# Full attention: row maxima split before the turning, four stores of 4 KB per unit, a lead of 11 row pairs

**Profile.** The page is one execution under the profiler, slowest core; times in us unless marked ns, Lnnn a source line. Parts: engine busy times, 40 slices in busy tenths (PEclk is TensorE's granted clock), DMA queues, the critical chain, the costliest instruction groups (busy, mean ns, idle before and its releaser), DMA issues. The chain is left out here.

```text
span 644.4 us, 11253 instructions; the slowest of 8 cores (636.2 to 644.4 us)
## 1 busy us (share of the span) xinstructions
PE 554.9 (86%) x3934; PEld 356.7 (55%) x3934; DVE 449.0 (70%) x1125; ACT 376.2 (58%) x845; POOL 243.9 (38%) x355
## 2 busy tenths in 40 slices
PE   2995699999999999379999957898989999688987
PEld 1642233333333334256777745786867777566877
DVE  4458979999999804658888974354567889765352
ACT  1340068888888885036787765633456677755431
POOL 1008201420003000025677523556545577623655
PEclk9996579999999999799999979898999999898999
DMA  7084763361020061100002103000032000100000
GB/s 203 21 264 101 108 85 132 52 74 60 2 77 8 3 168 34 41 1 1 6 5 103 42 1 83 1 4 1 2 106 41 6 6 6 50 25 5 5 34 33
DMA packets 31756, 32.21 MB, mean 50 GB/s; under 512 B 11962, under 2 KB 26323, under 8 KB 31700
## 3 DMA queue, kind: packets, MB, share of 16 engines
q1 hardware_dynamic: 30850, 30.45, 19.2%
q10 hardware_dynamic: 850, 1.05, 0.6%
HBM read 22.97 MB, written 7.34 MB: 47 GB/s over the span
## 5 line engine op out<-in xcount | busy, mean ns | idle before, releaser
L973 ACT ACTIVATE fa_P<-fa_pS 128x512 f32<-128x512 f32 x256 | 139.3, 597 | 61.6 <-PE fa_pS L870 54.7
L991 DVE TENSOR_REDUCE fa_mx<-fa_pR 128x2 f32<-128x1024 f32 x128 | 154.3, 1224 | 11.0 <-PE fa_pR L840 9.6
L1975 POOL TENSOR_TENSOR la_pn<-la_pr,la_ri 128x512 f32<-128x512 f32 (+1 forms) x64 | 70.0, 1101 | 74.3 <-DVE la_ri L2121 74.2
L1464 PE MATMUL la_bank<-lw_wqkv,la_xT 128*128 128x512 f32 x288 | 82.4, 425 | 7.3 <-DVE la_xT L2148 3.2
L887 PE MATMUL fa_pO<-fa_P,fa_V 128*32 128x256 f32 x1024 | 83.0, 397 | 2.8 <-ACT fa_OT L959 2.2
L1766 ACT ACTIVATE la_pr<-la_sm,la_mn 128x256 f32<-128x256 f32 (+1 forms) x128 | 62.1, 488 | 26.2 <-DVE la_mn L2112 17.0
L1563 PE MATMUL la_bank<-la_hT,lw_w 128*128 128x512 f32 x264 | 70.5, 416 | 5.8 <-DVE la_hT L2232 2.0
L2112 DVE CUSTOM_DVE_ANT_0 la_sm<-la_bank,lw_mask,la_rn 128x256 f32<-128x256 f32 (+1 forms) x128 | 53.2, 463 | 30.8 <-issue 30.8
L1464 PEld LDWEIGHTS la_bank<-lw_wqkv,la_xT 128*128 128x128 f32 x288 | 53.3, 197 | 22.7 <-ACT la_xT L1729 4.4
L1563 PEld LDWEIGHTS la_bank<-la_hT,lw_w 128*128 128x128 f32 x264 | 50.2, 197 | 19.5 <-DVE la_uF L2214 3.3
L1776 ACT COPY la_pT<-la_bank 128x512 f32<-128x512 f32 (+1 forms) x64 | 35.6, 556 | 26.2 <-PE la_bank L1510 16.1
(11 more groups left out here) (219 smaller groups left out, 974.4 us busy)
## 6 DMA issues: line engine op xcount, KB each, us to landing
parts_d<-pj_parts SPq DMA_DIRECT2D x8, 512.0 KB, 5.5
lw_stage<-in_L_ffn_wqkv SPq DMA_DIRECT2D x2, 1536.0 KB, 7.9
lw_stage<-in_L_ffn_w SPq DMA_DIRECT2D x4, 640.0 KB
lw_trig<-in_trig SPq DMA_DIRECT2D x2, 1024.0 KB, 6.2
fa_K<-parts_d SPq DMA_DIRECT2D x12, 128.0 KB, 4.5
fa_Q<-parts_d SPq DMA_DIRECT2D x12, 128.0 KB, 7.5
lw_stage<-in_L_ffn_w SPq DMA_DIRECT2D x2, 682.0 KB
pj_x<-in_L_attn_x SPq DMA_DIRECT2D x2, 512.0 KB, 9.8
```

The lines of the kernel that those rows point to most:

```text
L973: nc.scalar.activation(Pr[:, t % 2, h, :], pS[:, i % T, :], ACT.Exp).then_inc(exped.sem, 1)
L991: nc.vector.tensor_reduce(mx[:, half, :, a, q, kh], row_slot(("row", j)), AX.X, ALU.max).then_inc(row_free, 1)
L1464: last = nc.tensor.matmul(to, x_part(n, x, k), wqkv[:, y, k, j * INNER:(j + 1) * INNER], start=(i == 0), stop=(i == len(products) - 1))
L1975: nc.gpsimd.tensor_tensor(pn[:, hp % 2, :, lo:], pr[:, hp % 2, :, lo:], inv, ALU.mult).then_inc(s["weighted"].sem, 1)
```

**Timings so far.**

| what | value |
|---|---|
| median of 3 runs | 647.08 us (643.23, 647.08, 690.11) |
| the profiled execution | 646.18 us, span of its slowest core 644.4 us |
| spans of its cores | 636.2 to 644.4 us |
| TensorE, VectorE, ScalarE busy | 554.9, 449.0, 376.2 us |
| exponentials, L973 | 256, 139.3 us busy |
| row maxima, L991 | 128, 154.3 us busy |
| stores of the maxima, L765 | 64 issues, the first at 71.7, the last at 226.3 us |

**Reference program.**

```python
h = _layernorm(x) * (1 + ca) + sa                     # x: (8, 1024, 256)
# _L0_attn_ref: 16 heads of 16, 1024 queries and keys
q, k, v = ...                                         # projections, rope on q and k
scores = einsum('bhqd,bhkd->bhqk', q, k) / sqrt(16)
attn = softmax(scores, axis=-1)
out = einsum('bhqk,bhkd->bhqd', attn, v) @ wo.T
x = x + ga * out
# then two layers of windowed attention and feed-forward (_L0_ffn_ref), on _layernorm(x) * (1 + cb) + sb
```

**Modification.** The negated maxima are split into a high and a low part on VectorE before the turning, so that the turned tile has 32 rows instead of 16, with the high and low rows of a head next to each other. One copy takes it out of PSUM, where there were a copy and a subtraction. Each unit's rows are stored by four DMAs, each into two partitions (4 KB), instead of eight into one (2 KB). The lead is KB + 3 = 11 row pairs instead of 12, which moves the guard of the gates (GUARD_AT) from step 52 to step 53.

```diff
@@ -638,7 +638,7 @@
     UNITS = 2 * GROUPS
     STEPS = UNITS * KB
     ROWS = QB * PAIRS * 2
-    LEAD = KB + 4
+    LEAD = KB + 3
     NB = 3
     T = 3
     ROW_T = 2
@@ -685,7 +685,8 @@
 
         mx = sb("fa_mx", [P, 2, 2, PAIRS, QB, 2])
         nm = sb("fa_nm", [P, 2, MCOLS])
-        nrow = sb("fa_nrow", [MCOLS, 2, 2, P], F32R)
+        nm_parts = sb("fa_nm_parts", [P, 2, 2 * PAIRS, 2, QB], F32R)
+        nrow = sb("fa_nrow", [2 * MCOLS, 2, P], F32R)
         rec = sb("fa_rec", [P, 2, QB, GH])
         mods = fg.mods
         ga, gs = (w.wmod[0:B, 0, i * 2 * D:(i + 1) * 2 * D].rearrange("b (r c) -> b r c", r=2) for i in range(2))
@@ -712,7 +713,7 @@
         v_in = [None] + [Signal(sem(f"v_in{n}"), 16) for n in range(1, GROUPS)]
         v_spread = Signal(sem("v_spread"))
         steps, guarded = sem("steps"), sem("guarded")
-        max_in = [Arrivals([sem(f"max_in{half}{s}") for s in range(NB)], 128) for half in range(2)]
+        max_in = [Arrivals([sem(f"max_in{half}{s}") for s in range(NB)], 64) for half in range(2)]
 
         ones, V_ONES = sem("ones"), 1
         scored = Signal(sem("scored"), KB * GH)
@@ -720,7 +721,7 @@
         summed = Signal(sem("summed"), KB)
         o_out = Signal(sem("o_out"))
         row_full, row_free = sem("row_full"), sem("row_free")
-        neg, highs, inverse = Signal(sem("neg")), Signal(sem("highs")), Signal(sem("inverse"))
+        neg, inverse = Signal(sem("neg"), 3), Signal(sem("inverse"))
 
         x_in, mods_in, kept = sem("x_in"), sem("mods_in"), Signal(sem("kept"), 16)
         weighed, out_turned, out_high, projected = (
@@ -756,13 +757,13 @@
                 def max_rows(u):
                     n, s, half = place(u)
                     sp.wait_ge(row_free, slot_of["max", u] + 1)
-                    for part in range(2):
-                        for e in range(2):
-                            for a in range(PAIRS):
-                                at, col = e * TOP + SROWS + part, (e * PAIRS + a) * QB
-                                dst = Qs[s][at:at + 1, a, half * HALF:(half + 1) * HALF].bitcast(F32)
-                                src = nrow[col:col + QB, half, part, :].bitcast(F32)
-                                sp.dma_start(dst, src).then_inc(max_in[half].sems[s], 16)
+                    for e in range(2):
+                        for a in range(PAIRS):
+
+                            at, col = e * TOP + SROWS, (e * PAIRS + a) * 2 * QB
+                            dst = Qs[s][at:at + 2, a, half * HALF:(half + 1) * HALF].bitcast(F32)
+                            src = nrow[col:col + 2 * QB, half, :].bitcast(F32)
+                            sp.dma_start(dst, src).then_inc(max_in[half].sems[s], 16)
 
                 fg.settle(sp)
                 sp.wait_ge(ones, V_ONES + PADS)
@@ -845,7 +846,9 @@
                 def turn_max(u):
                     pe.wait_ge(neg.sem, neg.upto(u))
                     slot = row_slot(("max", u))
-                    nc.tensor.transpose(slot[0:MCOLS, 0, 0:P], nm[:, u % 2, :], ident[:]).then_inc(row_full, 1)
+                    nc.tensor.transpose(slot[0:2 * MCOLS, 0, 0:P],
+                                        nm_parts[:, u % 2].bitcast(F32).rearrange("p e s q -> p (e s q)"),
+                                        ident[:]).then_inc(row_full, 1)
 
                 def row_half(r, part):
                     if r < STEPS:
@@ -995,16 +998,19 @@
                     dve.wait_ge(row_free, slot_of["row", (u + 1) * ROWS - 1] + 1)
                     nc.vector.tensor_reduce(nm[:, u % 2, :], mx[:, u % 2].rearrange("p e a q k -> p (e a q) k"), AX.X,
                                             ALU.max, negate=True).then_inc(neg.sem, 1)
+                    whole = nm[:, u % 2, :].rearrange("p (e q) -> p e q", q=QB)
+                    high, low = nm_parts[:, u % 2, :, 0, :], nm_parts[:, u % 2, :, 1, :]
+                    dve.wait_ge(neg.sem, neg.upto(u, 1))
+                    nc.vector.tensor_copy(high, whole).then_inc(neg.sem, 1)
+                    dve.wait_ge(neg.sem, neg.upto(u, 2))
+                    nc.vector.tensor_tensor(low, whole, high.bitcast(F32), ALU.subtract).then_inc(neg.sem, 1)
 
                 def max_out(u):
                     n, s, half = place(u)
-                    neg_row = row_slot(("max", u))[0:MCOLS, 0, 0:P]
+                    neg_row = row_slot(("max", u))[0:2 * MCOLS, 0, 0:P]
                     if n >= 1:
                         dve.wait_ge(max_in[half].sems[(n - 1) % NB], max_in[half].upto(n - 1))
-                    nc.vector.tensor_copy(nrow[:, half, 0, :], neg_row).then_inc(highs.sem, 1)
-                    dve.wait_ge(highs.sem, highs.upto(u))
-                    nc.vector.tensor_tensor(nrow[:, half, 1, :], neg_row, nrow[:, half, 0, :].bitcast(F32),
-                                            ALU.subtract).then_inc(row_free, 1)
+                    nc.vector.tensor_copy(nrow[:, half, :], neg_row).then_inc(row_free, 1)
 
                 def row_pair(r):
                     if r < STEPS:
```

**Forecast.** VectorE's row maxima were to bound the attention stage, ScalarE's exponentials its end after the last pair; -2.36 + 0.17 + about 0.6 = -1.6 us, from about 645.2 to 643.6 us, range 640 to 648 us.

**Effect.** Run time went up by 1.2%.

The changed kernel takes 652.68 us (median of 4 runs, 651.27 to 653.22) against 645.37 us: 1.0118 times the time before, 95% interval 1.0089 to 1.0147. It is slower by 1.2%; 643.6 us was forecast, with 648 us as the upper bound. One execution of the kernel before (690.11 us) and one of an experiment's (680.43 us) fell in a slower state of the chip, so the ratios here go by the other executions, while the medians are over all.

A forecast was written before the change was run, and what follows sets the result against it.

The forecast's parts named there:

- The lead: End of the attention stage: 11 instead of 12 steps of scores remain behind the row maxima, taking 2.36 us off.
- The pair that leaves the lead: Row pair moved from the lead to under the scores: 2.46 us instead of 2.29 us, so 0.17 us comes back.
- The stores: Before the first scores: four issues at 0.64 us each take 2.5 us less, paying for the pair; later units likewise.
- The forecast's way to slower: At all eight units: larger DMAs over 1 us slower than estimated, scores wait 1 to 2 us each, about 654 us.
- The split: Per unit: two small VectorE operations before the turning, 0.28 us saved behind; 0.1 us net, up to 0.8 us in all.
- handed the time saved in full attention on to the layers behind: After the attention stage: the summed saving of 1.6 us, 0.25%, passes on to the layers that follow.

**Why the prediction was wrong.**

**The main cause.** The copy and the subtraction that split the maxima now stand between the last row maximum of a unit and the next one. There TensorE, in order, waits for VectorE before it can turn the maxima: the turning needs the place in PSUM that the next row maximum frees. When GpSimd is at work at that moment, the copy or the subtraction waits for GpSimd's operation to end: on the slowest core, in one unit, the copy took 1.34 us instead of 0.17 and the subtraction 0.73 us instead of 0.17. TensorE then stood 2.44 us, and behind such stops its clock fell to half on four of the eight cores. With GpSimd's work moved behind the split, the same change took 646.56 us, 1.0003 times the time before (0.9966 to 1.0041), where the change as made takes 1.0118 times.

**The lead: right behind the last row pair, too small in front.** The forecast was one step less behind the last row pair, 2.36 us. The stretch from the last negation to the last copy of the sums went from 34.72 to 32.36 us. The pair that leaves the lead was to cost 0.17 us, its 2.46 us under the scores against 2.29 us in the lead. But 2.46 us was read at the higher clock, and this pair runs at the lower one, where the row maxima under the scores start 1.48 to 2.16 us apart instead of 1.23 us, since they wait for TensorE's row scores (VectorE, slowest core before):

```profile
79.12 1.23 DVE L991 TENSOR_REDUCE fa_mx<-fa_pR 128x2 f32<-128x1024 f32 x1 [0.17 <-PE fa_pR L840]
80.60 1.23 DVE L991 TENSOR_REDUCE fa_mx<-fa_pR 128x2 f32<-128x1024 f32 x1 [0.25 <-PE fa_pR L840]
82.08 1.23 DVE L991 TENSOR_REDUCE fa_mx<-fa_pR 128x2 f32<-128x1024 f32 x1 [0.25 <-PE fa_pR L840]
84.24 1.23 DVE L991 TENSOR_REDUCE fa_mx<-fa_pR 128x2 f32<-128x1024 f32 x1 [0.93 <-PE fa_pR L840]
```

From the first negation to the second the eight cores average 22.9 us before and 23.7 us with the shorter lead and no split, 0.8 us more. Single cores scatter from 21.9 to 26.1 us in these two executions, so the size is rough.

**The stores: right.** Four issues were to take 2.5 us less than eight; they took 2.82 us instead of 5.09 us, 2.27 us less. Only the first unit's scores wait for them, 0.73 us where they waited 0.83 us before. With the lead put back to 12 the kernel took 654.25 us, so the shorter lead does not cause the loss; with the split left out, lead and larger stores kept, it took 646.20 us, so the stores do not either. The forecast's way to slower, late stores at all units, did not happen.

**The split: the step that failed.** The forecast gave it 0.1 us per unit net, up to 0.8 us in all and about 0.6 us in its sum: two small operations in front, one of 0.28 us saved behind. Two things were wrong in it.

- *It is 0.41 us per unit with GpSimd at rest, and nothing is saved.* The negation to the next row maximum grew from 0.11 to 0.52 us, since each operation waits for the one before. Behind the turning, the time from the copy to the next row maximum stays 0.68 us: in place of the subtraction VectorE waits 0.41 us for TensorE, which has its sums, scores and row scores still to do. The units went from 21.3 to 21.7 us; over the six from the second negation to the last that is 2.5 us and already eats the 2.36 us of the lead.
- *GpSimd was not looked at.* Before, only a reduction stood there, and that does not wait for GpSimd: it keeps 0.19 us with a GpSimd copy running beside it. The copy and the subtraction of the kernel before stood behind the turning and read the turned maxima from PSUM; in its profile they kept 0.27 to 0.28 us in all eight units of all cores, beside GpSimd's operations too. So GpSimd lengthened the split only when it was moved to the side where all its inputs lie in SBUF. With GpSimd's work moved away full attention averages 186.9 us instead of 190.6 us, so 3.7 us on an average core come from this meeting and from the lower clock behind it. The time goes by the slowest of eight cores, which loses more: one unit of core 6 took 27.64 us. Its negation came 2.13 us later to the next row maximum than before (2.24 against 0.11 us); the other 4.2 us lie behind the stop, where the clock is at half for about 10 us. How they divide between the slower clock and the refilling of the pipeline no run separates.

The two operations added alone to the kernel before made it 657.75 us, 1.0143 times as long (1.0096 to 1.0191), and leaving the split out of the changed kernel brought it back to 646.20 us. So the cause is shown from both sides: the two operations cause the loss, and moving GpSimd's work shows that their meeting with it makes up the larger part of it.

The Trainium skill states this meeting in "SBUF — State Buffer", section "Who interferes with whom": a VectorE instruction with two SBUF inputs contends with a GpSimd instruction that reads SBUF, copies and casts can when they run in a 2-port mode, and the reduction never does on trn2. The traces agree: the subtraction and the copy end with GpSimd's operations, within 0.03 us in that unit of the slowest core, and the reduction holds its 0.19 us. Which mode the copy ran in no row shows.

The clock: on the slowest core TensorE's granted clock was 1.00 until near the end of its stop of 2.44 us before the turning, and 0.50 right after it, the lower of its two levels (1.2 and 2.4 GHz). With GpSimd's work moved no core's clock fell between 100 and 250 us. The Trainium skill's "TensorE: Matmul & The Clock Gate", Part 1, says that the gate has these two levels and goes by how busy the engine has been. The trace agrees: in the same 20 us the granted clock averages 0.83 on the core that stopped and 1.00 on one that stopped for at most 1.3 us.

Open: the forecast handed the time saved in full attention on to the layers behind. Without the split full attention was 1.6 us shorter on average, but the whole kernel was not measurably faster (1.0004, 0.9985 to 1.0023). Nor is it the slowest core alone: over ten executions the spans of all cores average 639.6 us, against 639.7 us before (18 executions), with a mean granted clock of 0.948 against 0.950. In the one profile lower-clock stretches in the later layers were on four cores instead of one; what sets them wasn't tried. With GpSimd's work moved two of the ten executions still took 651.57 and 652.54 us, and no profile shows why.

**What to carry to other kernels.**

An operation moved to the other side of a transposition is priced where it lands: ask which engine waits in order behind it, and whether what it frees on the far side is on anybody's path. For each VectorE copy, cast or two-input operation on SBUF in such a place, look at GpSimd's row at the same moment: a 0.17 us subtraction lasted 1.79 us beside a GpSimd operation of 1.82 us. When eight cores run and the slowest counts, a stop that lowers the clock on some of them costs more than its mean: full attention took 196.3 us on the slowest core and 190.6 us on average.

**What the runs showed that was not expected.**

- A subtraction of 128x16 lasted up to 1.79 us beside GpSimd's 1.8 us operations in the changed kernel, and a copy of the same size up to 3.13 us beside a GpSimd operation of 4.54 us with the two operations added to the kernel before; a reduction of 128x32 next to them kept 0.19 us. The profile shows this wait inside the operation's own duration and not as idle time with a releaser.
- A GpSimd operation that meets the split can cost far more than the wait: a unit with a stop of 2.44 us before the turning was 5.9 us longer than an undisturbed one of the same kernel (27.64 against 21.73 us).
- The meeting differs from core to core: in one execution of the changed kernel the third interval between negations was 22.3 us on three cores and 23.0 to 27.6 us on the others.
